# TensorE's order in a fused attention and MLP block: a penalty per place and a wider window

### What does this kernel compute?

```python
mod = (_silu(c) @ wmod).reshape(2, 6, 1, -1)          # sa, ca, ga, sb, cb, gb
h = _layernorm(x) * (1 + ca) + sa
q, k, v = h @ wq.T, h @ wk.T, h @ wv.T                # 16 heads; 4 groups; 4 groups
att = softmax(where(causal, -inf, q @ k.T / 4))       # 2048 x 2048 per head
x = x + ga * ((att @ v) @ wo.T)
h = _layernorm(x) * (1 + cb) + sb
x = x + gb * (relu(h @ W1 + b1) @ W2 + b2)
```

### What was edited?

The time at which the model would let a step start is now raised by 10 ns for each place at which the step stands in the list before it is compared, and heads up to 32 places past the oldest may be taken, where it was 16.

```diff
-WINDOW = 16
+WINDOW, LATER = 32, 10
...
     while any(queues):
         oldest = min(q[-1][0] for q in queues if q)
-        _, _, q = min((model.starts(q[-1][1]), q[-1][0], n) for n, q in enumerate(queues)
+        _, _, q = min((model.starts(q[-1][1]) + LATER * q[-1][0], q[-1][0], n) for n, q in enumerate(queues)
                       if q and q[-1][0] <= oldest + WINDOW)
         fitted.append(queues[q].pop()[1])
```

### What did one profiled run look like?

The page is one execution under the profiler, slowest core; times in us unless marked ns, Lnnn a source line. Parts: engine busy times, 40 slices in busy tenths (PEclk is TensorE's granted clock), DMA queues, the critical chain, the costliest instruction groups (busy, mean ns, idle before and its releaser), DMA issues.

```text
span 1143.0 us, 38026 instructions
## 1 busy us (share of the span) xinstructions
PE 1073.7 (94%) x16128; PEld 569.4 (50%) x16128; DVE 858.7 (75%) x2268; ACT 749.0 (66%) x1567; POOL 232.0 (20%) x381
## 2 busy tenths in 40 slices
PE   6587999999999999999989989999999999999978
PEld 5243455644555444545545645564455554354455
DVE  3789968888879989883596866888887999987020
ACT  4365776486875678777675467648687567877941
POOL 3442331121210112201161153112121011210030
PEclk9788999998999999999999999999899999999999
DMA  9700050001300001300122205000130000000000
GB/s 270 100 4 3 2 71 2 22 21 30 44 2 11 30 3 39 35 2 3 35 46 32 77 15 71 3 21 2 29 44 2 12 12 3 2 2 2 3 20 19
DMA packets 32378, 32.77 MB, mean 29 GB/s; under 512 B 4560, under 2 KB 31440, under 8 KB 32208
## 3 DMA queue, kind: packets, MB, share of 16 engines
q1 hardware_dynamic: 31664, 29.81, 13.8%
q10 hardware_dynamic: 544, 0.53, 0.1%
HBM read 10.10 MB, written 4.19 MB: 13 GB/s over the span
## 4 chain that ended last, share of the span: by engine, by line
PE 75%; DVE 7%; ACT 6%; issue 5%; POOL 2%; DMA 0%; SPq 0%; DVEq 0%; ACTq 0%; POOLq 0%
PE psum L1117 46%; PE psum L1156 17%; PE psum L1123 4%; PE psum L1124 4%; PE psum L1125 3%; ACT probs L921 3%; DVE row_max L991 2%; DVE scratch L996 2%; ACT xn L929 1%; DVE stats L1023 1%; PE psum L1205 1%; POOL h_part L878 1%; ACT hT L961 1%; DVE o_tok L1039 0%; ACT o_sb L939 0%
## 5 line engine op out<-in xcount | busy, mean ns | idle before, releaser
L921 ACT ACTIVATE probs<-psum 128x512 f32<-128x512 f32 (+3 forms) x1280 | 593.2, 553 | 248.1 <-PE psum L1117 245.4
L991 DVE TENSOR_REDUCE row_max<-psum 128x1 f32<-128x512 f32 x768 | 500.1, 683 | 91.1 <-PE psum L1117 86.0
L1117 PE MATMUL psum<-k_stack,q_stack 96*32 96x512 bf16 (+3 forms) x5120 | 402.8, 354 | 10.9 <-DVE row_max L996 6.5
L1117 PE MATMUL psum<-q_stack,k_stack 98*32 98x512 bf16 (+3 forms) x5120 | 389.1, 351 | 14.2 <-ACT probs L921 4.9
L1156 PE MATMUL psum<-probs,values 128*32 128x512 f32 (+3 forms) x2560 | 295.2, 532 | 6.2 <-POOL probs L891 3.2
L996 DVE CUSTOM_DVE_ANT_0 scratch<-psum,causal 128x128 bf16<-128x128 f32 (+3 forms) x512 | 242.2, 483 | 53.2 <-PE psum L1117 27.6
L1117 PEld LDWEIGHTS psum<-k_stack,q_stack 96*32 96x32 bf16 x5120 | 146.5, 97 | 205.5 <-issue 57.1
L1117 PEld LDWEIGHTS psum<-q_stack,k_stack 98*32 98x32 bf16 x5120 | 145.8, 96 | 177.7 <-ACT probs L921 56.9
L891 POOL TENSOR_SCALAR_AFFINE_SELECT probs<-probs 128x256 f32<-128x256 f32 x256 | 103.4, 409 | 635.2 <-ACT probs L921 633.0
L1117 PE MATMUL psum<-wdown_g,relu 128*32 128x256 f32 x2048 | 131.1, 379 | 0.0
L1156 PEld LDWEIGHTS psum<-probs,values 128*32 128x32 f32 x2560 | 76.6, 110 | 51.7 <-ACT o_sb L939 7.0
(11 more groups left out here) (86 smaller groups left out, 595.6 us busy)
## 6 DMA issues: line engine op xcount, KB each, us to landing
q_stack<-part SPq DMA_DIRECT2D x96, 128.0 KB, 4.7
xs<-x SPq DMA_DIRECT2D x8, 512.0 KB, 3.8
out<-xs SPq DMA_DIRECT2D x16, 256.0 KB, 2.2
k_stack<-part SPq DMA_DIRECT2D x48, 64.0 KB, 3.0
wdown_g<-w_down SPq DMA_DIRECT2D x2, 1024.0 KB, 10.1
relu<-w_mod SPq DMA_DIRECT2D x1, 1024.0 KB, 7.7
probs<-w_up SPq DMA_DIRECT2D x1, 1024.0 KB, 10.3
relu<-w_mod ACTq DMA_DIRECT2D x1, 512.0 KB, 5.5
```

Of the source, the lines that this page charges most:

```text
L921: nc.scalar.activation(probs[:, u % PROBS, h, first:], psum[:, bank_of[step], first:], ACT.Exp, scale=SCALE).then_inc(s_exp, 1)
L991: nc.vector.tensor_reduce(to, psum[:, bank, :], AX_X, ALU.max).then_inc(s_max_free, 1)
L1117: last = nc.tensor.matmul(to[slices(t, VW)], w[:, slices(t, VW)], moving, start=start, stop=stop, skip_group_check=True)
```

### What were the times without the change?

| | before |
|---|---|
| time, median of 3 | 1141.28 us (1138.88 to 1144.71) |
| the profiled execution's own time | 1144.71 us |
| its span | 1143.0 us |
| TensorE (PE) busy | 1073.7 us, 94% |
| VectorE (DVE) busy | 858.7 us, 75% |
| ScalarE (ACT) busy | 749.0 us, 66% |
| GpSimd (POOL) busy | 232.0 us, 20% |
| share of PE in the chain that ended last | 75% |

### What happened to the run time?

New time over old: 0.9863, so faster.

The changed kernel takes 1125.99 us, median of 4 runs (1124.78 to 1128.16), beside 1141.70 us for the kernel before, median of 4 (1138.88 to 1144.71). The ratio is 0.9863, 95% interval 0.9843 to 0.9884: 15.7 us, or 1.4%, faster. The two profiled executions lie further apart, 1143.0 and 1124.3 us of span, because that of before is one of its longer ones.

A forecast was written before the change was run, and what follows sets the result against it. The prediction took TensorE to bound the kernel. From 1141 us it took 3 for the start and 2.5 for later waits, and added 1.5 for more switches: about 1137 us, range 1127 to 1147.

The forecast's parts named there:

- only TensorE's idle time and its switches can move: Whole kernel: TensorE is full in the long rounds and no product goes, leaving idle time and switches of about 0.1 us.
- term for the waits on maxima and exponentials: Later waits of 6.1 and 5.0 us: a wider window lets other work cover some, returning 2 to 3 us.
- At the start the wider window fills a gap of 4.77 us with maxima: Before the first scores: 32 places let the remaining maxima be made there, gaining 2 to 4 us, together with some clock.
- Runs of full-width products are broken up: Beyond ten places the penalty outweighs the 100 ns for a switch: 10 to 20 more switches cost 1 to 2 us.
- A wider window lets other work cover waits: Later waits on maxima and exponentials: other work covers some, the penalty protects older steps; 2 to 3 us back.
- the prediction's slower case: Some 1149 us if steps taken ahead get inputs late, VectorE or ScalarE stand and TensorE runs dry in short rounds.

### Why was the prediction wrong?

The prediction said 1137 us, 1127 to 1147, with faster, same and slower at 0.39, 0.39 and 0.22; measured were 1125.99 us. A gain was forecast, but of about 4 us where 15.7 were measured, and the time fell 1 us outside the range. The step that failed is the first: that only TensorE's idle time and its switches can move, which put the clock at nothing, together with a term for the waits on maxima and exponentials (2 to 3 us) that took them for waits to be covered by other work. Most of the waits on maxima, and the loss of clock behind two of them, came from one product of VectorE that was held up three times, worth 10.9 us.

The main cause of the gain is one that the prediction had not seen at all. In the kernel before, three times in a run, GpSimd began to add the down bias to the residual (2.35 us, two float32 operands in SBUF) just ahead of VectorE's product of the turned outputs with their inverse sums. The product, 0.43 us otherwise, then took 2.2 to 2.6 us and ended 0.28 us after the addition had ended (a "meeting" below). The reductions behind it came late, TensorE stood for 1.8 to 2.0 us for a PSUM bank, and in two of the three places its granted clock fell to 0.50 within this wait and stayed there for 6.8 us, some 6 us of them full work. Such a place cost 4.4 to 4.5 us (so much shorter was the work around it once the meeting was prevented), of which TensorE's idle time shows 1.8 us; the third cost 2.1 us. The change shifts the two instructions by fractions of a us, and none of the 32 products is held up any more. With nothing changed in the kernel before but a wait that puts the addition behind the product in those three chunks, it took 1133.22 us in place of 1144.12 us: a ratio of 0.9904, where the whole change has 0.9863. That is 10.9 us, about two thirds of the effect.

The hold-up could have been read from the trace of before, though not from its page, which does not list this product and names a reduction as what ended TensorE's waits. The durations of the product's line show it: 426 ns is the median of 32, 2570 ns the longest. "SBUF — State Buffer" of the Trainium skill, section "SBUF: two separate sides", says that a GpSimd instruction that reads SBUF and a VectorE instruction with two SBUF inputs contend for a port pair that whichever starts first holds for its whole length. The trace agrees: started 0.44 us behind the addition, the product ended 0.28 us after it; and where the product started 0.14 us ahead (139.53 us before), it took its usual 0.43 us, and the addition took 2.52 us in place of 2.35 to 2.40.

The steps of the prediction, one by one:

- TensorE bounds the kernel, and only its idle time and its switches can move. The first half held: 94 and 95% busy. The second is the step that failed: its busy time also moves with the granted clock. Loss to the clock was 28.6 us of the profiled span before and 23.6 us after. Two losses of 3.4 us each (6.83 us at 0.50, from 269.55 and 812.27 us), which began within waits of 1.8 us, are among those that went; a new one of the same size, from 103.79 us, took part of that back. The prediction read a clock of 0.78 at the start and left out the two dips in the middle, where the mean clock before was 0.97 from 200 to 300 and from 800 to 900 us, with TensorE otherwise nearly full.
- At the start the wider window fills a gap of 4.77 us with maxima, 2 to 4 us. It did not happen. After the change the same 12 steps are made there, and the gap is 5.06 us. The window was not what limited them: with the window of 32 and no penalty it is the same 12 steps again. Why no more are laid there is open. The first scores come 1.1 us earlier than before (57.41 and 58.51 us), which comes from ahead of the gap: the transpose for the first round's rows, which was at 50.25 us, is at 48.86 us.
- Waits on maxima and exponentials shrink by 2 to 3 us. They went from 6.1 to 1.6 us and from 5.0 to 3.5 us, 6.0 us in all. The forecast was low, and its mechanism is not what did it: 5.7 of the 6.1 us followed from the three held-up products (1.83, 1.83 and 2.03 us at 270, 813 and 981 us). What the forecast had in mind shows elsewhere and smaller: at 159.29 and 702.40 us TensorE waited 1.16 and 1.05 us ahead of the up projection, and after the change it does not, where the transposes that feed the projection follow that round's small transpose by 0.15 us and not by 2.39.
- Runs of full-width products are broken up, 10 to 20 more switches, 1 to 2 us. The list has 133 switches in place of 105, 28 more, so at the prediction's 0.1 us each they would cost 2.8 us, an estimate that no run isolates; more switches came than forecast.
- A wider window lets other work cover waits. By itself the opposite: with the window of 32 and no penalty the kernel took 1152.64 us beside 1144.12 (ratio 1.0073), with three waits of about 6 us for DMAs. That is about the size of the prediction's slower case, 1149 us, but only for the window, and TensorE waited on DMAs there rather than on VectorE or ScalarE. With the penalty added, as in the change, TensorE's longest wait from 100 to 1050 us is 4.0 us.

The two parts are thus unequal. The penalty alone, with the window of 16, took 1133.34 us, a ratio of 0.9907, and 0.9834 once its own three meetings, at other places than before, are prevented by the same kind of wait. The window then has nothing to add. In the change it helped by chance, in that it moved those meetings apart, one of them by 0.07 us only.

What stays open: the 5 to 6 us beyond the meetings are spread over many rounds, 2 us around each of the two up projections and 1.4 us ahead of the first scores being the largest parts that the traces place; against them, the 2.1 us of the third meeting cannot be found in the changed kernel, whose piece of work there takes 47.7 us as before. No run isolates them, nor which of the hundreds of moved steps shifts the addition against the product.

### What carries over to other kernels?

When only the order changes and the time moves by a per cent, cut both traces at the same step of the work and compare piece by piece; a gain that sits in two pieces of thirty is an event, not a better order. Look at the maximum beside the median of each line on VectorE and GpSimd before tuning an order around what they seem to cost, and put one instruction explicitly behind the other where they collide: two lines here brought two thirds of what the scheduler's new constants did. The chunks for these lines were chosen from the trace of each order; a wait in every chunk, which might hold for any order, was not tried. Where a chip's order is searched by measured time, test each constant alone, and take out such events first: the penalty alone measured 0.9% faster and the window alone 0.7% slower, but beside orders that have no meetings either they are some 0.7% faster (a ratio of 0.9834 against 0.9904) and 1.7% slower.

### What did the runs show of the hardware?

- A float32 product of two SBUF operands on VectorE, 0.43 us, took 2.19 to 2.58 us in all six cases (three in the kernel before, three with the penalty alone) in which a GpSimd addition of 2.35 to 2.39 us had begun 0.04 to 0.44 us ahead of it, and ended 0.28 us after it. Where the product began first, by 0.07 to 0.15 us, it took its 0.43 us and the addition 2.52 to 2.59 us. VectorE's reductions from PSUM ran beside the same GpSimd addition at their usual 0.68 us.
- Within a wait of TensorE of 1.83 us, after one of 0.50 us, the granted clock fell from 1.00 to 0.50 (2.4 to 1.2 GHz) and stayed there for 6.83 us, 5.90 us of them busy; with the wait prevented it stayed at 1.00. The wait that ended at 980.78 us before, 2.03 us long, left it at 1.00, and that place cost 2.1 us in place of 4.4. A short wait on a busy TensorE can cost more than twice its length: 4.4 us for 1.8 us.
